# A graph attention layer: one drain of TensorE per step carries the signals of all its products

**Profile.** How to read it: one execution, slowest core, us unless ns; L and a number is a source line. 1 busy time by engine, 2 the same in 40 slices (tenths; PEclk the granted TensorE clock), 3 DMA queues, 4 the chain that set the end, 5 groups by cost and what they waited for, 6 DMA issues and landing times.

```text
span 1310.6 us, 18833 instructions
## 1 busy us (share of the span) xinstructions
PE 921.0 (70%) x5180; PEld 810.6 (62%) x5180; DVE 1004.6 (77%) x1852; ACT 539.3 (41%) x980; POOL 772.8 (59%) x859
## 2 busy tenths in 40 slices
PE   9923667777668777765775877587677677767677
PEld 4513556676557666765665766586566667666676
DVE  3655777877878777778887779777778798777996
ACT  5623443444444344433443444344434333333422
POOL 0067666666666656666666556666666666666640
PEclk9965555555655555556555555555655555555555
DMA  8965556555555465545654555555554445555410
GB/s 324 371 212 172 178 161 169 156 158 147 169 161 156 133 167 163 161 131 161 169 166 127 155 160 164 148 152 158 166 164 148 137 139 156 149 140 153 137 38 12
DMA packets 121375, 209.25 MB, mean 160 GB/s; under 512 B 22845, under 2 KB 79546, under 8 KB 121166
## 3 DMA queue, kind: packets, MB, share of 16 engines
q0 software_dynamic: 37632, 102.81, 27.8%
q1 hardware_dynamic: 82626, 102.94, 25.7%
q10 hardware_dynamic: 1008, 2.25, 0.5%
HBM read 176.92 MB, written 30.99 MB: 159 GB/s over the span
## 4 chain that ended last, share of the span: by engine, by line
DVE 34%; issue 28%; PE 17%; another core or an unknown queue 13%; DMA 2%; DVEq 2%; ACT 2%; SPq 0%; ACTq 0%
DVE LW L1279 5%; PE pp L1818 5%; PE pp L1765 4%; DVE av L647 4%; DVE pool L1341 4%; DVE pool L1370 3%; DVE pool L1245 3%; DVE pool L1267 3%; PE pp L555 3%; PE pp L1803 2%; DVE Tt L1257 2%; DVE Yt L1327 2%; DVE ohn L631 2%; DVE Mt L1356 1%
## 5 line engine op out<-in xcount | busy, mean ns | idle before, releaser
L1657 POOL DMA_INDIRECT ring<-KVtab,kvi x784 | 756.3, 965 | 487.0 <-issue 207.8
L1765 PE MATMUL pp<-qwin,pool 128*128 128x128 bf16 x2352 | 284.6, 303 | 161.2 <-issue 118.9
L1765 PEld LDWEIGHTS pp<-qwin,pool 128*128 128x128 bf16 x2352 | 252.5, 147 | 202.0 <-issue 198.6
L1818 PE MATMUL pp<-ohn,av 128*128 128x32 f32 x1464 | 322.3, 387 | 24.2 <-issue 23.9
L1818 PEld LDWEIGHTS pp<-ohn,av 128*128 128x128 f32 x1464 | 318.4, 323 | 23.6 <-issue 22.7
L1267 DVE TENSOR_TENSOR pool<-pp,ring 128x512 f32<-128x512 f32 x196 | 133.6, 682 | 107.7 <-remote 79.9
L867 ACT ACTIVATE pool<-rkb,npid 128x512 bf16<-128x512 bf16 x196 | 139.6, 712 | 104.7 <-DMA rkb<-Ktab 52.0
L1803 PEld LDWEIGHTS pp<-sel,pool 120*128 120x128 f32 (+1 forms) x536 | 130.4, 325 | 61.7 <-issue 60.9
L1803 PE MATMUL pp<-sel,pool 120*128 120x24 f32 (+1 forms) x536 | 130.2, 393 | 46.2 <-issue 37.1
L647 DVE TENSOR_TENSOR av<-ring,pp 128x512 f32<-128x512 f32 x183 | 124.4, 680 | 46.4 <-remote 44.2
L871 ACT ACTIVATE pool<-pool,one 128x512 bf16<-128x512 bf16 x196 | 141.4, 722 | 6.3
(11 more groups left out here) (130 smaller groups left out, 874.9 us busy)
## 6 DMA issues: line engine op xcount, KB each, us to landing
rkb<-Ktab SPq DMA_DIRECT2D x196, 128.0 KB
mk<-Mtab SPq DMA_DIRECT2D x201, 100.2 KB
qwin<-Qfast SPq DMA_DIRECT2D x196, 96.0 KB
KVtab<-pool SPq DMA_DIRECT2D x25, 640.0 KB, 5.8
ring<-KVtab,kvi POOLq DMA_INDIRECT x784
Qfast<-pool SPq DMA_DIRECT2D x21, 480.0 KB
Qfast<-ring SPq DMA_DIRECT2D x4, 480.0 KB
xs<-in_x_b SPq DMA_DIRECT2D x5, 320.0 KB
```

The lines of the kernel that those rows point to most:

```text
L1657: e.indirect_dma_start(kv[:, home(m), j, :], None, KV, bass.IndirectOffsetOnAxis(kvi[:, 4 * q + j:4 * q + j + 1], 0)).then_inc(kv_in[m % 6 ...
L1765: last = e.matmul(pp[2 + m % 2][:, j * C:(j + 1) * C], ohr[:, m % OR, j * C:(j + 1) * C], qwin[:, m % 2, k * C:(k + 1) * C], start=(k == 0 ...
L1818: last = e.matmul(sums_at(f), weighed_at(f)[:, j, :], hot_at(f)[:, j, :], start=(j == 0), stop=(j == 3))
```

**Timings so far.**

| what | value |
|---|---|
| time, median of 3 (lowest, highest) | 1312.37 us (1310.92, 1318.68) |
| time of the profiled execution | 1312.34 us |
| its span | 1310.6 us |
| VectorE (DVE) busy | 1004.6 us, 77% |
| TensorE (PE) busy | 921.0 us, 70% |
| GpSimd (POOL) busy | 772.8 us, 59% |
| ScalarE (ACT) busy | 539.3 us, 41% |
| chain that ended last | DVE 34%, issue 28%, PE 17%, another core or an unknown queue 13% |

**Computes.**

```python
for r in range(R):
    mask = edge_types == r
    q = jnp.einsum('eh,khd->ekd', x_dst, W_Q[r])
    k = jnp.einsum('eh,khd->ekd', x_src, W_K[r])
    v = jnp.einsum('eh,khd->ekd', x_src, W_V[r])
    logits = (q * k).sum(-1) / scale + attn_bias[r][None, :]
...
    sum_exp = jax.ops.segment_sum(exp_l, dst, num_segments=n)
    attn = exp_l / (sum_exp[dst] + 1e-12)
    out = out + jax.ops.segment_sum(attn[:, :, None] * v, dst, num_segments=n)
out = out.reshape(n, HIDDEN)
out = out @ out_proj_w.T + out_proj_b
```

**Patch.** The spread of the queries moves from the head of a step to the end of the step before it. No product of the loop carries a signal any more; at the end of each step a DRAIN of TensorE adds to the semaphore of the spread queries, and single instructions after it add to the semaphores of the other jobs of the step. What follows the loop is as before. (`signals=False` leaves out a job's own signal; the same three lines stand in `turn`, `back`, `collect` and `project`.)

```diff
-            def queries(m):
+            def queries(m, signals=True):
                 e.wait_ge(onehot, m + 1)
                 e.wait_ge(qwin_in[m % 3], 16 * (m // 3 + 1))
                 if m >= 2:
...
-                last.then_inc(q_expanded, 1)
+                if signals:
+                    last.then_inc(q_expanded, 1)
...
                     e.matmul(P, xqT[:, n % 2, :], wq[:, r0:r1, :].rearrange("p r c -> p (r c)"), start=True,
-                             stop=True).then_inc(qsum, 1)
+                             stop=True)
                 else:
                     e.matmul(parts(P), negb[:, :], stc[:, r0:r1, part - 1, :], start=False, stop=True,
-                             skip_group_check=True).then_inc(qsum, 1)
+                             skip_group_check=True)
...
-            queries(0)
+            queries(0, False)
+            queries(1, False)
+            e.drain().then_inc(q_expanded, 2)
             for s in range(END):
-                queries(s + 1)
                 if s in plan.turn:
-                    turn(plan.turn[s], 128)
+                    turn(plan.turn[s], 128, False)
...
                 for d in plan.done.get(s, []):
-                    project(d)
+                    project(d, False)
                 for f in range(collected_until(s - 1), collected_until(s)):
-                    collect(f)
+                    collect(f, False)
                 n, part = divmod(s, QSTEPS)
-                if part < 6 and n < len(LATER_Q):
+                later = part < 6 and n < len(LATER_Q)
+                if later:
                     make_q(n, part)
                 for i in plan.back.get(s, []):
-                    back(i)
+                    back(i, False)
+                if s + 2 <= END:
+                    queries(s + 2, False)
+                    e.drain().then_inc(q_expanded, 1)
+                else:
+                    e.drain()
+                if s in plan.turn:
+                    e.sem_inc(turned, 1)
+                if plan.done.get(s, []):
+                    e.sem_inc(projected, len(plan.done[s]))
+                if collected_until(s) > collected_until(s - 1):
+                    e.sem_inc(collected, collected_until(s) - collected_until(s - 1))
+                if later:
+                    e.sem_inc(qsum, 1)
+                if plan.back.get(s, []):
+                    e.sem_inc(attn, len(plan.back[s]))
```

More of the change, by code:

```diff
@@ L1766, in queries, with turn @@
                                         qwin[:, m % 2, k * C:(k + 1) * C], start=(k == 0), stop=(k == 2))
-                last.then_inc(q_expanded, 1)
-            def turn(i, n):
+                if signals:
+                    last.then_inc(q_expanded, 1)
+            def turn(i, n, signals=True):
                 first = 512 * (i - min(i, LASTW))
@@ L1782, in turn, with back @@
                                        ident[0:n, 0:n])
-                last.then_inc(turned, 1)
-            def back(n):
+                if signals:
+                    last.then_inc(turned, 1)
+            def back(n, signals=True):
                 e.wait_ge(weight, WEIGH[min(n + 1, LASTW)])
@@ L1805, in back, with collect @@
                                     sel.rearrange("p g h -> p (g h)"), start=True, stop=True)
-                last.then_inc(attn, 1)
-            def collect(f):
+                if signals:
+                    last.then_inc(attn, 1)
+            def collect(f, signals=True):
                 if f in BY_POOL:
@@ L1819, in collect, with project @@
                                     start=(j == 0), stop=(j == 3))
-                last.then_inc(collected, 1)
-            def project(o):
+                if signals:
+                    last.then_inc(collected, 1)
+            def project(o, signals=True):
                 b = plan.order[o]
-                e.matmul(project_at(o), aggT[:, b * 128:(b + 1) * 128], woT[:, :], start=True,
-                         stop=True).then_inc(projected, 1)
+                last = e.matmul(project_at(o), aggT[:, b * 128:(b + 1) * 128], woT[:, :], start=True, stop=True)
+                if signals:
+                    last.then_inc(projected, 1)
             def make_q(n, turn):
```

**Estimate beforehand.** No engine is full (VectorE, the busiest, works 77% of the span), so waits were taken to bound the loop. 1312 us less 80 of waits given back plus 20 of exposed drain tails made 1252 us, range 1170 to 1345.

**Outcome.** Change in run time: +4.6%.

The kernel became slower: 1373.50 us (median of 9, 1369.72 to 1376.59) beside 1312.66 us of the kernel before (median of 10), a ratio of 1.0456 with a 95% interval of 1.0437 to 1.0474, or 61 us more.

What follows compares the result with a forecast made beforehand.

Steps and rivals of the forecast that it cites:

- TensorE's signals come late, and a drain makes them come on time: In TensorE's loop: waits look like late signals, up to 5 us in one example; increments after a drain come on time.
- About 80 us of VectorE's 132 us of waits come back: VectorE, 200 to 1200 us: of 132 us lost to releases on no engine's record, timely increments give back about 80.
- A late signal waits for a spread of 1.49 us, mostly inside the slack of one step: At each step's end: signals wait for a 1.49 us spread, mostly inside slack, since VectorE takes them a step later.
- The drain exposes the tail of the last product, 20 us on the path: At each step's drain: 0.18 us of tail exposed, 35 us in 193 steps, 20 counted since TensorE idles 30%.
- The stated way to the other side: Lateness in products holds TensorE at drains; batching puts 0.3 us of spread on each step's path: 1370 us; slower, chance 0.32.

**Why the prediction was wrong.**

A gain of 60 us was forecast, and 61 us were lost. The main cause is that TensorE's signals are now given only at the end of its step, above all that of the turned logits, for which VectorE's forward scan waits: with that one signal late, no drain and all else as before, the kernel was 2.45% slower (1331.32 us, interval 2.03% to 2.87%), over half of the 4.56%. The scan's idle time, summed over the trace, was 21 us before, 232 us with that signal alone late, and 241 us with the change. Given back to its own job in the changed kernel, this signal alone returned a third of the loss (1350.08 us, 3.03% slower than before): VectorE then waited for the signals of the sums and of the weights, which were still late.

- **"TensorE's signals come late, and a drain makes them come on time": this step failed.** That signals come long after the records is so: the 132 us of releases without a named releaser all came from TensorE's semaphores, and in the forecast's example the table product, whose record ends at 711.43 us, gave its signal at 716.46, 0.02 us before ScalarE's copy started. But the forecast read the end of a product's record as the end of the product. With a drain added behind products that still signal themselves, the drain ended 0.03 us after the product's own signal (median of 172 steps), and that signal came 0.93 us after the record's end; VectorE's waits from 200 to 1200 us were 186 us, against 188 before. So the lateness is in the completion itself, or in the records' model of it, and a drain has nothing to give back. In the change's own trace, where the products carry no signal at all, the drain still ends on average 0.83 us after the record of the last product. Of TensorE's records the Trainium skill says, in "Perfetto Trace Analysis", section "Tensor Engine Instruction (MATMUL, LD_WEIGHTS)", that the end is estimated from the instruction's size, and that the semaphore is updated only once PSUM has acknowledged the bytes. The trace agrees that the two can lie apart, with 3.5 us between record and drain in one step.
- **"About 80 us of VectorE's 132 us of waits come back": the waits moved.** The product with the keys and the weighing lost nearly all of theirs, since VectorE now arrives there later, held up at the scan: from 200 to 1200 us, 18.2 us of waits there became 189.0 us, and all of VectorE's waits rose from 188 to 228 us.
- **"A late signal waits for a spread of 1.49 us, mostly inside the slack of one step": this was the term mis-sized, counted at nothing.** The turned logits, made at the head of a step, wait for all that stands behind them in it. In the 63 steps of the change that turn logits, the drain ended on average 5.50 us after the record of the last transpose: 3.39 us of other products' records, 1.05 us in which TensorE stood idle, and 1.05 us from the last record to the end of the drain. VectorE was free for the scan 1.88 us after that transpose, so with the increment it stood idle 3.8 us. Behind a bare drain, where the transposes still signal themselves, their signal came on average 0.69 us after the record (50 signals that the trace shows). The other jobs' signals have little slack either: with them late and the turned logits on time, without a drain, the ratio was 1.0122.
- **"The drain exposes the tail of the last product, 20 us on the path": the right sign for the drain alone, at over twice the size.** A bare drain in each step cost 0.66%, 8.7 us, with gaps of 0.14 us behind it, and with the single increments beside it, with nobody waiting for them, 0.61%. What was left out is that the price changes once the signals are late. All signals late without a drain took 1.0244; with the drain and the increments behind which they are given, 1.0456, so 2.1% more for the same drain that costs 0.6% where signals are on time. Likewise with all but the turned logits late: 1.0122 without the drain, 1.0303 with it. Part of this is that signals come later still; part can be that TensorE, now 35% of the chain that ended last with its weight loads and sequencer, no longer has idle time to take the gaps in. No run separates these two. TensorE's clock explains little of it: the mean granted clock was 0.555 of full speed before, 0.543 with the change, and 0.546 with the bare drain that cost 0.66%, each near the lower of its two levels (1.2 of 2.4 GHz).
- **The stated way to the other side, 1370 us, came close (1373.5), by another route in part.** Its premise, that the lateness is not in the signals and a drain waits it out, is what the drains showed. It priced the batching at 0.3 us in each step; the steps did grow by 0.32 us. But it put the spread on the path in each step, where mostly one signal in each third step lengthened, by about 3.6 us of idle time before each of 66 scans (239.0 / 66). That the two come to the same sum is luck.

**What to carry to other kernels.**

A signal belongs on the last product of the job that it reports: moved to the end of a step it waits for all that stands behind that job, and costs time wherever the consumer was already near it, and one such signal can cost as much as all together. Before calling a signal late, check the releaser's end against the semaphore's own update and something that really waits for completion, as a drain, since the ends of TensorE's records lay up to microseconds ahead of both here. Test the gap and the delay apart: the same drain with its increments cost 0.6% with on-time signals and 2.1% with late ones.

**What the runs showed of the hardware that was not expected.**

A product's completion can lie far behind its record: in the kernel after, 59% of the drains ended over 0.2 us after the record of the last product before them, for the same 21 products by 0.02 us in one step and by 3.5 us in another. What holds TensorE in those steps is not settled: by the trace the one-hot matrix, the query window and VectorE's product before were done before the first product of every spread started. It is not a slower pace of the products alone: in the kernel before, four jobs whose records end between 711.33 and 714.37 us gave their signals within 0.25 us, from 716.43 to 716.68, and the spread among them, recorded as 1.49 us long, signalled 0.13 us after the job before it.

Behind a bare drain TensorE's next weight load started 0.14 us later in the median, mostly with one wait in between (0.05 us where there was none), and each single increment added 0.15 us. Doubling that gap over the kernel, from 30 to 68 us, did not change the time while the signals were on time (1.0066 and 1.0061).
